# Row scatters of one token group spread differently over the last attention group, and one small Silu placed ahead of the last FFN

### What is the reference?

```python
x = x + attn1(layernorm(x))              # 16 heads, causal softmax
flat = layernorm(x).reshape(-1, 128)     # 4096 tokens
logits = flat @ Wr.T
weights, ids = top_k(logits, 2); weights = softmax(weights)
h = einsum('nc,efc->nef', flat, W1)      # 8 experts
val, gate = h[..., :256], h[..., 256:]
act = val * silu(gate)
expert_outputs = einsum('nef,ecf->nec', act, W2)
x = x + einsum('nec,ne->nc', expert_outputs, router_weights)
```

### Which lines change?

GpSimd's slot behind the two masks of a duo issued one scatter of an earlier group. For g = 5 it now issues two in each of the duos 0 to 3 and none in the duos 4 to 7; for the other groups nothing changes. ScalarE runs one Silu on one column of the identity into a corner of `sg`, after the loop of attention and ahead of the copy of the last values product.

```diff
-            def scattered(n):
-                return lambda grp: routed(grp, n // K1, n % K1), NOW + 2
+            def scattered(i):
+                def stage(grp):
+                    early = grp.g == READY
+                    for n in range(2 * i, min(2 * i + 2, GT * K1)) if early else (i,):
+                        routed(grp, n // K1, n % K1)
+                return stage, NOW + 2
...
+            act.activation(sg[:, 1, 0:1], ident[:, 0:1], ACT.Silu)
             raw_out(last, ND - 1)
             d_in(0, 0)
             d_in(1, 1)
```

### What does the profiler show before the change?

One profiled execution on the slowest core, in us unless ns is written; L12 is line 12 of the kernel. 1 busy time (PEld: TensorE's weight loads), 2 busy tenths in 40 slices (PEclk: granted clock), 3 DMA queues, 4 the chain that ended last, 5 costly groups with the idle time before them and its releaser, 6 DMA issues.

```text
span 853.7 us, 19609 instructions
## 1 busy us (share of the span) xinstructions
PE 726.4 (85%) x6004; PEld 497.4 (58%) x6004; DVE 615.7 (72%) x2732; ACT 409.5 (48%) x989; POOL 357.8 (42%) x539
## 2 busy tenths in 40 slices
PE   6889999887999948688898989989897969999970
PEld 2556666653555524566666667767665746666650
DVE  4468999875766655777888887888788736755546
ACT  4356666533222234455555555555464444445544
POOL 2345555433776420111233333334333354676550
PEclk9699999879999978699999998999799989999995
DMA  8999711110699834359665756565637112233219
GB/s 204 339 407 405 269 51 51 50 51 19 234 402 403 345 114 125 99 158 294 184 193 148 212 149 175 154 166 156 158 124 208 45 39 69 75 98 84 75 47 295
DMA packets 84537, 146.72 MB, mean 172 GB/s; under 512 B 9787, under 2 KB 41540, under 8 KB 84184
## 3 DMA queue, kind: packets, MB, share of 16 engines
q1 hardware_dynamic: 76920, 132.45, 48.6%
q0 software_dynamic: 6368, 12.54, 4.6%
q10 hardware_dynamic: 1152, 0.52, 0.2%
HBM read 72.36 MB, written 51.12 MB: 145 GB/s over the span
## 4 chain that ended last, share of the span: by engine, by line
PE 57%; DVE 23%; DMA 6%; ACT 6%; issue 5%; POOL 2%; SPq 0%; POOLq 0%; ACTq 0%; DVEq 0%
PE banks L2057 7%; PE banks L1917 6%; PE bank L1825 4%; PE banks L1807 4%; PE bank L2071 3%; PE bank L1959 3%; PE bank L1942 3%; PE bank L1675 3%; DVE sb_scratch L1368 2%; DVE sb_st L1019 2%; PE bank L1943 2%; DVE sb_QK L1094 2%; PE bank L1978 2%; PE bank L2063 2%; DMA sb_S<-sb_mT 2%
## 5 line engine op out<-in xcount | busy, mean ns | idle before, releaser
L916 ACT ACTIVATE sb_PT<-bank 128x384 f32<-128x384 f32 x256 | 121.5, 491 | 118.5 <-PE bank L1945 67.8
L696 POOL TENSOR_SCALAR_AFFINE_SELECT sb_PT<-sb_PT 128x256 f32<-128x256 f32 x128 | 51.1, 404 | 203.8 <-ACT sb_PT L916 203.2
L1917 PE MATMUL banks<-sb_S 120*128 120x256 f32 x512 | 120.9, 319 | 16.0 <-DVE sb_mx L1368 12.7
L1942 PE MATMUL bank<-sb_S 122*128 122x256 f32 x256 | 99.0, 387 | 13.1 <-DMA sb_S<-sb_mT 7.6
L1368 DVE CUSTOM_DVE_ANT_0 sb_scratch<-banks,sb_maskq 128x256 bf16<-128x256 f32 x256 | 107.4, 420 | 0.0
L1366 DVE CUSTOM_DVE_ANT_0 sb_scratch<-banks,sb_maskq 128x128 bf16<-128x128 f32 x256 | 74.0, 289 | 46.3 <-PE banks L1917 37.8
L1917 PEld LDWEIGHTS banks<-sb_S 120*128 120x128 f32 x512 | 82.2, 200 | 35.3 <-issue 18.3
L719 POOL DMA_INDIRECT rows_out<-sb_yd,sb_dest x71 | 69.0, 972 | 36.0 <-DVE sb_dest L1571 22.7
L2057 PE MATMUL banks<-sb_w1d,sb_xdT 128*128 x142 | 75.5, 614 | 1.1 <-issue 0.6
L1943 PE MATMUL bank<-sb_S 122*128 122x256 f32 x256 | 73.5, 287 | 0.0
L682 POOL DMA_INDIRECT rows_in<-sb_xg,sb_srow x64 | 63.6, 993 | 22.7 <-issue 20.8
(11 more groups left out here) (326 smaller groups left out, 1740.6 us busy)
## 6 DMA issues: line engine op xcount, KB each, us to landing
sb_S<-sb_RR SPq DMA_DIRECT2D x56, 384.0 KB
rows_in<-sb_zrow SPq DMA_DIRECT2D x8, 2080.0 KB
sb_w1r<-w SPq DMA_DIRECT2D x32, 512.0 KB, 5.9
sb_w2r<-w SPq DMA_DIRECT2D x32, 512.0 KB, 7.9
sb_S<-parts SPq DMA_DIRECT2D x128, 96.0 KB
parts<-sb_qkh SPq DMA_DIRECT2D x32, 256.0 KB, 2.4
rows_out<-sb_zblock SPq DMA_DIRECT2D x8, 768.0 KB
sb_R<-rows_out SPq DMA_DIRECT2D x7, 768.0 KB, 6.1
```

What stands on the lines that cost most here:

```text
L916: act.activation(PT[:, i % 2, n, :], bank[4 + n % 2][:, P:512], ACT.Exp, scale=SCORE_SCALE).then_inc(s_exp, 1)
L1917: last = pe.matmul(bank[b][:, c * 2 * P:(c + 1) * 2 * P], SQ[0:KM, 2 * r + h, n0:n0 + P], keys, start=(c == 0), stop=(c == 1), skip_group_ ...
L1942: pe.matmul(bk[:, 0:2 * P], k1, q, start=True, stop=False, skip_group_check=True)
```

### What were the times without the change?

| what | value |
|---|---|
| median of 3 runs | 857.71 us |
| lowest and highest run | 854.59 and 858.07 us |
| the profiled execution, its own time | 855.47 us |
| span of the profiled execution | 853.7 us |
| TensorE busy | 726.4 us (85%) |
| VectorE busy | 615.7 us (72%) |
| ScalarE busy | 409.5 us (48%) |
| GpSimd busy | 357.8 us (42%) |

### Faster or slower?

New time over old: 0.9953, so close to no change.

The changed kernel takes 850.23 us (median of 19 runs, 844.83 to 854.66); the kernel before, measured beside it, 854.59 us (19 runs, 846.1 to 858.41). The ratio is 0.9953 with a 95% interval of 0.9931 to 0.9975, so the changed kernel is 4.0 us faster (854.59 x 0.0047), between 2.1 and 5.9. The 857.71 us known ahead were the median of three runs of the kernel before; with the ratio they become 853.7. The profiled execution took 848.64 us.

A forecast was written before the change was run, and what follows sets the result against it. TensorE's wait for the first gathered tiles, gated by the last scatter, was taken as the bound at the passage. Savings of 3.2, 1.2 and 0.3 us sum to 4.7 us, from 857.71 us known ahead; forecast 853.0 us, range 850.3 to 856.3.

The forecast's parts named there:

- the scatters are free: GpSimd in the last attention group: extra scatters, about 1 us each, fall into gaps between masks and should cost nothing.
- The opposite case: On GpSimd, scatter pairs delay masks over 1 us per duo, falling clock takes half the gain: about 863 us; slower 0.05.
- the clock: TensorE behind the passage: unfallen clock, first hidden product 0.86 instead of 2.07 us, 1.2 less; transposes perhaps 0.3.
- the small Silu earns little by itself: ScalarE at the passage: the 1.28 us table load already runs beside the slow hidden product, so moving it earns little.
- the wait: TensorE between last values product and second FFN: earlier tile loads start the first hidden product near 698.1, 3.2 us earlier.
- The Silu's delay of the raw copy: ScalarE behind the last exponential: table load and small Silu end 0.4 us later than the values product's copy started before.

### Why was the prediction right, and where it was not?

**The cause.** The kernel became 4.0 us faster (ratio 0.9953, 0.9931 to 0.9975). What is shown of this is a shorter wait: the first tiles of the last FFN are now loaded before TensorE needs them. Before, SyncE could not load them until the eighth scatter of the sixth group had landed, behind the last causal mask; TensorE ended the last values product at 696.54 and started the first hidden product (the FFN's first matmul with W1) at 701.32, 4.78 us later. After, the loads start 9.7 us ahead of the end of the values product, and the hidden product starts 2.15 us behind it. With both parts of the change in place but the loads held until about when the last scatter used to land, the stretch from the values product to the fifth tile's load was 8.92 us again (9.44 before, 5.45 after), and at equal granted clock the kernel took the time of before (-0.1 +- 0.8 us, against -2.4 +- 0.7 for the change). That shows that the shorter wait comes from the earlier loads. The plain ratio of that kernel, 0.9970 (0.9940 to 1.0001), overlaps the change's, so it does not tell the two apart. Of the 4.0 us, about 2.4 are thus shown to be the loads, and the rest is not. In the executions compared, the mean granted clock was 0.9411 in the changed kernel and 0.9393 in the one before, but it was as high, 0.9412 and 0.9415, in the two kernels that kept the long wait (both parts with the loads held, and the Silu added alone). So nothing here shows that the change earned the rest.

**Right: the scatters are free.** It was said that two scatters per duo fit GpSimd's gaps. From the masks of the last group's first duo to those of its seventh it is 31.92 us before and 31.64 after. The opposite case, masks late by over a microsecond per duo and half of the gain lost to the clock, had been put at about 863 us. That is more than its terms give: 855.4 with half of the gain, and four pairs at a little over 1 us each, come to about 860.

**Right: the small Silu earns little by itself.** It was said that the table load ran beside the first hidden product anyway. With the Silu added alone, the stretch from the values product to the fifth load stayed at 9.43 us (9.44 before), and at equal clock the kernel took 0.9 +- 0.8 us more, for which the trace shows no place. With the scatters moved and no Silu, the table load ran from 689.04 to 690.32, and ScalarE still waited 1.03 us for TensorE behind it. On the new path the Silu costs: the first hidden product started 1.95 us behind the values product without it and 2.15 with it, although TensorE's clock in that stretch was 0.63 without it and 1.00 with it. In whole times this does not show (-1.9 +- 0.8 us at equal clock without the Silu, -2.4 +- 0.7 with it). The Trainium skill, page "ScalarE: Activation LUTs", section "What ACT_TABLE_LOAD costs", gives about 1283 ns for the load; the trace agrees with 1.28 us. The same section adds a drain that makes every switch about 2.66 us. Here the two differ: the last exponential ended at 692.86 and the Silu began at 694.17, 1.31 us later; the measurement decides.

**Wrong in size: the wait.** The prediction had the first hidden product 3.2 us earlier; it came 2.63 us earlier (4.78 less 2.15). The missed part is the second tile. TensorE transposes both tiles before it multiplies the first. That second transpose waited 0.91 us for ScalarE's copy of the first tile (to 695.17), and the hidden product came another 0.69 us after the transpose had ended, behind the second copy (0.28 us at 695.51). The estimate had gone straight from the first tile's copy to the product. The Silu's delay of the raw copy was over-sized, which made up for a part of it: 0.4 us was expected; the copy began 0.27 us behind the values product instead of 0.05, 0.22 later.

**Right as a mechanism, not shown as a gain: the clock.** The prediction counted 1.2 us for the hidden product and 0.3 for the transposes as saved, on the ground that the clock would not fall. In the profiled execution it did not fall in that stretch: the first hidden product took 1.12 us at a granted clock of 1.00 (0.95 less than before; the estimate had put a later product's 0.86 in its place), and the stretch from it to the fifth load 3.30 us instead of 4.66, so 1.36 us. That this is the clock was shown on the kernel before: with matmuls that nothing reads put into the wait, which stayed as long (4.76 us), the same stretch fell from 4.66 to 3.30 us.

But this 1.36 us is not a gain that the change is shown to make. In the profile of the kernel with the scatters moved and no Silu, the wait was as short (1.95 us) and the clock fell all the same: 2.07 and 4.66 us. And in the profile of the changed kernel the clock had fallen earlier, in the last duos: from the seventh duo's masks to the end of the last values product it took 9.42 us, against 7.08 before. That fall is not of the change either, as the kernels with the Silu alone and with the matmuls that nothing reads, whose instructions are those of the kernel before up to that point, took 9.31 and 9.23 us there. So the wait gives 2.6 to 2.8 us in both traces with the loads early. The clock's 1.36 us came, in the traces at hand, only where the clock had already fallen in the last duos; how often that happens in the changed kernel stays open, as one profile of it was taken. The wait's 2.63 and the clock's 1.36 add up to the profile's 3.99 us (9.44 less 5.45), against 4.7 predicted, but the 2.34 us lost just ahead belong to the same account. That the gain at equal clock, 2.4 us, is near the wait's 2.63 fits this division; that the measured 4.0 us is near the predicted 4.7, of which 1.5 were clock, is in part luck. The Trainium skill, page "TensorE: Matmul & The Clock Gate", section "Part 1: The HAM clock gate", says the clock has two levels and that the number of slow matmuls differs between executions of one kernel. The traces agree: the same product took 2.07 or 1.12 us, and the same instructions of the last duos 7.08, 9.31 or 9.23 us in three executions.

**Not of the change.** The two profiles differ by 4.87 us already at the seventh duo's masks (689.46 less 684.59), and by 2.53 us at the end of the last values product. Most of the spread between executions of one kernel (846.1 to 858.41 us before) goes with their mean clock, 0.58 us per 0.001; the profiled execution before had 0.932 and the one after 0.945. At that slope the 0.013 between them are 7.5 us, more than the whole 6.8 us between the spans. So the profiles' difference ahead of the passage says nothing about the change.

### What carries over to other kernels?

At a passage between stages, look for a last small transfer that gates the first loads of the next stage; if its data were ready long before, issue it in earlier gaps, and what stays is only the copies between the engines. Follow every instruction that stands ahead of the first useful one in each engine's order, not the shortest chain of data. A gain made of clock should be counted as a chance, not as a sum: read from a trace what the slow stretch costs, look whether it only moved to a neighbouring stretch, and compare whole times at equal granted clock when executions spread more than the change is worth.

### What did the runs show of the hardware that was not expected?

The clock's cost at the passage took only two values: from the first hidden product to the fifth load it was 3.30 us in two traces and 4.66 or 4.67 us in four, whatever the kernel. The last duos were two-valued as well: 7.1 us from the seventh duo's masks to the end of the values product in two traces (7.08 and 7.13) and 9.2 to 9.4 in four, with a clock of 1.00 and 0.50 there. A short wait does not settle whether the clock falls: with the scatters alone, idle stretches of TensorE of 0.71 and 0.55 us around the transposes went with a fall, and in the changed kernel stretches of 0.91 and 0.69 us did not.

In these six traces the fall went with what came before. In the two whose clock was up in the last duos (the kernel before and the scatters alone) it fell at the passage, with a wait of 4.78 and of 1.95 us. In the four whose clock had been down there and had come back, it fell again where the wait was long and empty (4.76 us with the Silu alone, 4.26 with the loads held), and not where the wait was short (2.15 us in the changed kernel) or filled with matmuls (4.76 us). So the clock that held in the filled wait is not explained by the earlier fall alone. Rows of the trace with the filled wait (columns as in the earlier trace rows):

```profile
690.00:697.00 7.00, 6.82 (x40) 5.53 (x40) 2.93 (x23) 2.90 (x7) 2.93 (x6) 0.53 0.04 12
697.00:702.00 5.00, 4.22 (x36) 2.12 (x34) 0.68 (x4) 1.58 (x3) 2.72 (x4) 1.00 0.19 43
702.00:708.00 6.00, 5.17 (x22) 2.27 (x21) 2.07 (x9) 3.05 (x7) 4.71 (x5) 1.00 0.32 89
```

These are single traces of each kernel: a pattern, not a rule.

Most of the time's spread goes with the execution's mean granted clock: over 83 executions of five kernels that differ little, a common slope of -0.58 us per 0.001 leaves a standard deviation of 1.15 us, where the 26 times of the kernel before have one of 3.0 us.
